# A burst of unread matmuls at the start of a DLRM tower on eight cores

## The chip, the cores and the metric

The kernel runs on the 8 cores of one Trainium2 chip, each core with its own share of the batch (256 of 2048 rows) and all tables and weights in reach. Cores 0 to 3 are one die, 4 to 7 the other. The metric is the device time in microseconds of the slowest core.

## The reference

Thirty-two embedding tables (1000 to 125000 rows of 64 floats) are looked up by `ids`; every pair of the 32 fields gives one number through its own 64x64 matrix; the 496 numbers and 16 dense values go through a small MLP. All is float32.

```python
e = jnp.stack([tbl_0[ids[:, 0]], ..., tbl_31[ids[:, 31]]], axis=1)   # 2048 x 32 x 64
row, col = np.triu_indices(32, k=1)
z = jnp.einsum('bni,oni,bno->bn', e[:, row], kernel, e[:, col])      # kernel 64 x 496 x 64
h = jnp.concatenate([z, dense_ctx], axis=1)
h = jnp.maximum(h @ W_top1 + b_top1, 0.0)                            # 512 x 512
h = jnp.maximum(h @ W_top2 + b_top2, 0.0)                            # 512 x 256
y = h @ W_top3
```

## The kernel before, in words

Each core works on 256 rows of the batch, transposed: fields and embedding dimension stand on the partitions, the batch in the free dimension. The 32 fields are taken in 16 phases of two (`ORDER`), so that one phase fills 128 partitions of `e_t[:, p, :]`.

A phase gets its two fields in one of two ways. Phases 0, 2, 4 and 6 (`LOOKUP_FIELDS`) look up small tables by matmul: the table lies in SBUF in 8 chunks (`looked_in`), VectorE makes for each chunk and field a one-hot by comparing the wanted ids with the row numbers (`one_hot_chunk`, L459), and TensorE multiplies chunk by one-hot into a PSUM bank (`look_up`, L342), both fields in one bank, one in partitions 0 to 63 and one in 64 to 127. The other phases gather rows by GpSimd's indirect DMA into `stage` (L267) and transpose them on TensorE with two transposes (`transpose_phase`, L332). In either case ScalarE copies the bank to `e_t` (L486) and half of it to `e_tail` (L488). There are two banks for this, `e_ps` and, for phases 1, 3 and 5, `z_ps`. So the lookup of phase 2 writes the bank of phase 0 and waits until both copies of phase 0 are done (L326).

The pairs are formed in items (`form`, L370): four matmuls with `k_sb` weights into one of three `t_ps` slots, which VectorE multiplies with `e_t` rows into `prod` (L453) and TensorE sums over the partitions with a selector (`sum_two`, L390). The MLP follows at the end (L395, L414, L420).

Each engine has its instructions in the order in which its block is written, and waits on semaphores. TensorE's order at the start is: lookup of phase 0, the wait for the identity, transposes of phase 1, lookup of phase 2, item 0 and so on. VectorE makes 32 one-hots (two tables), then 16 of the third, then multiplies. SyncE issues all large loads: ids, row numbers, wanted ids and table of lookup 0, identity, those of lookup 1, then the weights. An fp32 matmul of the program appears as two passes in the trace, each a weight load and a matmul.

`h1_sb` is written by the MLP's first layer at the very end and read by nothing before it. `t_ps` slot 0 is first written by item 0, with a start flag.

Of the kernel before, what the change touches and what calls it, by code (L numbers as in the profile page):

```python
# [21 lines left out]
H1_BLOCKS, H2_BLOCKS = H1 // 128, H2 // 128  # L22

T_SLOTS = 3
PROD_SLOTS = 8
Z_BANK_PHASES = (1, 3, 5)

# [119 lines left out]
def dlrm_tower(nc, ids, lookup_ids, lookup_rows, tables, lookup_tables, k_phases, k_tails, w1, b1, w2, b2, w3, dense,  # L147
               sel_in, ident_in, y_out):
    ctx = ExitStack()
    with ctx:  # L150
# [6 lines left out]
        def sem(name):  # L157
            return ctx.enter_context(nc.semaphore(name))
# [11 lines left out]
        e_tail = sb("e_tail", [128, TAILS, N])  # L170
        prod = sb("prod", [128, PROD_SLOTS // 2, 4, 2, N])

# [14 lines left out]
        h1_sb = sb("h1_sb", [128, H1_BLOCKS, N])  # L187
# [5 lines left out]

        t_ps = psum("t_ps", [128, T_SLOTS, 4, N])

# [2 lines left out]

        ident_loaded = sem("ident_loaded")
        sel_loaded = sem("sel_loaded")  # L200
        idx_loaded = sem("idx_loaded")
        rows_loaded = sem("rows_loaded")
        wanted_loaded = [sem(f"wanted_loaded{p}") for p in LOOKUP_PHASES]
# [32 lines left out]
        def prod_slot(i):  # L236
            return prod[:, i // 2 % (PROD_SLOTS // 2), :, i % 2, :]

# [13 lines left out]
        @block.gpsimd  # L252
        def _(pool):
            nc.gpsimd.memset(dense_sb[:], 0.0).then_inc(dense_zeroed, 1)
            pool.wait_ge(idx_loaded, 16)
            for p in range(PHASES):
                if p in LOOKUP_PHASES:
                    continue
                for field in range(2):
                    if p >= 8:  # L260

                        pool.wait_ge(items_formed, gather_after(p, field))
                    elif p >= 5:
                        pool.wait_ge(e_t_ready, p - 3 + field)
                    for sub in range(SUBS):
                        column = (p * 2 + field) * SUBS + sub
                        pool.indirect_dma_start(  # L267
                            stage[:, p, sub, field, :], None, tables[2 * p + field],
                            bass.IndirectOffsetOnAxis(
                                ap=idx[:, column:column + 1].bitcast(U32), axis=0),  # L270
                        ).then_inc(gathered[p], 16)
            for n, i in enumerate(POOL_ITEMS):
                pool.wait_ge(items_summed, i // 2 * 2 - PROD_SLOTS + 2)
                pool.wait_ge(items_copied, n + 1)
                nc.gpsimd.tensor_tensor(  # L275
                    by_pairs(prod_slot(i)), by_pairs(t_sb[:]), rows_of(i), ALU.mult
                ).then_inc(pool_multiplied, 1)
# [41 lines left out]

        @block.tensor  # L320
        def _(pe):
            def transpose_phase(p):

                before = p - 2 if p in Z_BANK_PHASES else p - 1 if p - 1 not in Z_BANK_PHASES else p - 2
                if before >= 0:
                    pe.wait_ge(e_tail_ready, before + 1)  # L326
                if p in LOOKUP_PHASES:
                    look_up(p)
                    return
                pe.wait_ge(gathered[p], 2 * SUBS * 16)  # L330
                for sub in range(SUBS):
                    last = nc.tensor.transpose(e_out(p)[:, sub * 128:(sub + 1) * 128],  # L332
                                               stage[:, p, sub].rearrange("p f d -> p (f d)"), ident[:])
                last.then_inc(transposed, 1)

            def look_up(p):
                n = LOOKUP_PHASES.index(p)
                pe.wait_ge(lookups_loaded[n], 16)
                for j in range(LOOKUP_CHUNKS):
                    pe.wait_ge(one_hot_ready, n * LOOKUP_CHUNKS + j + 1)  # L340
                    for field, here in enumerate(HALVES):
                        last = nc.tensor.matmul(e_out(p)[here], looked_in[:, n, field, j],  # L342
                                                one_hot[n][:, j, field],
                                                start=j == 0, stop=j == LOOKUP_CHUNKS - 1)
                last.then_inc(transposed, 1)

            def form(i):
                phase, units, group = ITEM_LIST[i]
                slot = i % T_SLOTS
                pe.wait_ge(e_t_ready, phase + 1)  # L350
                if i >= T_SLOTS:

                    wait_multiplied(pe, i - T_SLOTS, items_multiplied, items_copied)
                if units is None:
# [49 lines left out]
            def mlp_end():  # L404
# [16 lines left out]
                                            start=j == 0, stop=j == H2_BLOCKS - 1)  # L421
                last.then_inc(y_formed, 1)

            look_up(0)
            pe.wait_ge(ident_loaded, 16)
            for i in range(ITEMS):
# [16 lines left out]
        @block.vector  # L443
        def _(dve):
            def multiply(i):
                if i >= PROD_SLOTS:
                    dve.wait_ge(items_summed, i // 2 * 2 - PROD_SLOTS + 2)
                if ITEM_LIST[i][1] is None:
                    dve.wait_ge(e_tail_ready, ITEM_LIST[i][0] + 1)
                else:  # L450
                    dve.wait_ge(e_t_ready, ITEM_LIST[i][0] + 1)
                dve.wait_ge(items_formed, i + 1)
                nc.vector.tensor_tensor(  # L453
                    by_pairs(prod_slot(i)), by_pairs(t_ps[:, i % T_SLOTS]), rows_of(i), ALU.mult
                ).then_inc(items_multiplied, 1)

            def one_hot_chunk(n, j):
                for field in range(2):
                    last = nc.vector.tensor_scalar(one_hot[n][:, j, field], wanted[:, n, field],  # L459
                                                   row_of[:, j:j + 1], None, ALU.is_equal)  # L460
                last.then_inc(one_hot_ready, 1)

            dve.wait_ge(rows_loaded, 16)
            for n in range(2):
                dve.wait_ge(wanted_loaded[n], 16)
                for j in range(LOOKUP_CHUNKS):
                    one_hot_chunk(n, j)
            for i in range(ITEMS):
                for n, j in one_hots_before(i):
                    if j == 0:  # L470
                        dve.wait_ge(wanted_loaded[n], 16)
                    one_hot_chunk(n, j)
                if i not in POOL_ITEMS:
                    multiply(i)

            dve.wait_ge(dense_loaded, 4 * 16)
            dve.wait_ge(items_summed, ITEMS)
            for j in range(2):
                nc.vector.tensor_tensor(z_sb[:, 2 + j, :], z_ps[:, j, :], dense_sb[:, j, :], ALU.add
                                        ).then_inc(z_stored, 1)  # L480

        @block.scalar
        def _(act):
# [6 lines left out]
            def copy_item(i):  # L490
                n = POOL_ITEMS.index(i)
                act.wait_ge(items_formed, i + 1)
                if n > 0:
                    act.wait_ge(pool_multiplied, n)
                nc.scalar.copy(t_sb[:], t_ps[:, i % T_SLOTS]).then_inc(items_copied, 1)  # L495

# [102 lines left out]
```

## Time and profile before

| | us |
|---|---|
| median of 3 runs (lowest, highest) | 144.75 (144.55, 145.71) |
| profiled execution, its own time | 145.14 |
| span of its slowest core (core 2) | 143.5 |
| spans of the eight cores | 138.2 to 143.5 |
| TensorE busy on core 2 | 126.5 (88% of the span) |
| VectorE busy on core 2 | 88.5 (62%) |

The span runs from the first to the last instruction of a core. The time of the execution is longer by what lies around it. The trace has all eight cores; unless another is named, a row is of core 2. PE is TensorE's matmuls, PEld its weight loads, DVE VectorE, ACT ScalarE, POOL GpSimd. In the first tenth of the span TensorE has no work; VectorE begins when the wanted ids have landed, and TensorE when the first table and the first one-hots are there.

### The profile page before, as it was taken

Reading aid. Unit: us, or ns where it says so; the run is one execution under the profiler, and the core shown is the slowest. Engines: PE = TensorE matmul, PEld = TensorE weight load, DVE = VectorE, ACT = ScalarE, POOL = GpSimd, SP = SyncE. Lnnn points to the kernel's source line nnn. Section 1 sums busy time; section 2 is a strip of 40 time slices with the busy share of each in tenths; the row PEclk is TensorE's granted clock in tenths of the full one; section 3 lists DMA queues with packets and bytes.
Section 4 is the critical chain, followed back from the end, with each engine's and each line's share of the span. In section 5 each row is a group of like instructions: output and inputs, shape, how many; then the busy total and the mean of one; then the engine's idle time right before and its main releaser. Section 6 shows DMA issues by size and latency. Waiting matters only on the chain.

```text
span 143.5 us, 2816 instructions; the slowest of 8 cores (138.2 to 143.5 us)
## 1 busy us (share of the span) xinstructions
PE 126.5 (88%) x964; PEld 75.8 (53%) x964; DVE 88.5 (62%) x125; ACT 18.9 (13%) x46; POOL 57.5 (40%) x56
## 2 busy tenths in 40 slices
PE   0049677959789999999999999999999999999993
PEld 0036455637443645547466484664845647446880
DVE  0089998927343968596796967969677566542000
ACT  0300312021010210201020011200104022000133
POOL 2776297737550737253524535335001451600000
PEclk9999999999968999999999999999999999999999
DMA  1899986736333526272618940110000000000000
GB/s 29 184 271 235 278 267 195 162 95 202 87 91 114 186 52 240 21 245 35 257 18 255 342 160 18 18 23 9 9 0 7 0 0 5 0 0 0 0 0 5
DMA packets 6319, 14.76 MB, mean 103 GB/s; under 512 B 2073, under 2 KB 2586, under 8 KB 6178
## 3 DMA queue, kind: packets, MB, share of 16 engines
q1 hardware_dynamic: 4768, 13.00, 30.0%
q0 software_dynamic: 1536, 1.58, 5.9%
q8 instruction: 9, 0.15, 0.4%
q14 instruction: 4, 0.03, 0.1%
q10 hardware_dynamic: 2, 0.00, 0.0%
HBM read 14.57 MB, written 0.00 MB: 102 GB/s over the span
## 4 chain that ended last, share of the span: by engine, by line
PE 84%; DVE 6%; DMA 4%; issue 2%; ACT 1%; SPq 1%; ACTq 0%; DVEq 0%
PE t_ps L370 42%; PE z_ps L390 21%; PE e_ps L342 8%; DVE prod L459 6%; PE t_ps L395 5%; DMA wanted<-lookup_ids_in 4%; PE t_ps L362 3%; PE e_ps L332 2%; PE t_ps L414 2%; ACT e_t L486 1%; PE t_ps L420 1%; PE z_ps L332 1%; ACT h_sb L503 0%; SPq L293 0%; SPq L292 0%
## 5 line engine op out<-in xcount | busy, mean ns | idle before, releaser
L453 DVE TENSOR_TENSOR prod<-t_ps,e_t 128x1024 f32<-128x1024 f32 x57 | 67.6, 1220 | 31.3 <-PE t_ps L370 28.5
L267 POOL DMA_INDIRECT stage<-table,idx x48 | 49.7, 1035 | 49.1 <-PE t_ps L370 30.6
L370 PE MATMUL t_ps<-e_t,k_sb 64*128 64x256 f32 x480 | 61.7, 395 | 4.5 <-ACT e_t L486 3.7
L370 PEld LDWEIGHTS t_ps<-e_t,k_sb 64*128 64x128 f32 x480 | 45.2, 188 | 23.7 <-issue 20.7
L390 PE MATMUL z_ps<-prod,sel 128*32 128x512 f32 x248 | 30.7, 612 | 0.0
L342 PE MATMUL e_ps<-prod,looked_in 128*64 128x256 f32 x64 | 9.4, 459 | 10.3 <-DVE prod L459 10.3
L486 ACT COPY e_t<-e_ps 128x256 f32<-128x256 f32 x13 | 4.8, 372 | 77.1 <-PE e_ps L332 41.0
L390 PEld LDWEIGHTS z_ps<-prod,sel 128*32 128x32 f32 x248 | 6.5, 111 | 15.4 <-issue 15.4
L459 DVE TENSOR_SCALAR prod<-wanted,row_of 128x256 f32<-128x256 int32 x32 | 9.4, 371 | 7.6 <-DMA wanted<-lookup_ids_in 7.6
L275 POOL TENSOR_TENSOR prod<-t_sb,e_t 128x1024 f32<-128x1024 f32 x3 | 7.1, 2372 | 17.0 <-ACT t_sb L495 17.0
L342 PEld LDWEIGHTS e_ps<-prod,looked_in 128*64 128x64 f32 x64 | 6.1, 167 | 12.9 <-issue 11.9
L459 DVE TENSOR_SCALAR k_sb<-wanted,row_of 128x256 f32<-128x256 int32 x32 | 9.0, 346 | 0.0
L395 PE MATMUL t_ps<-z_sb,w_sb 128*128 128x256 f32 x32 | 7.4, 386 | 0.0
L342 PE MATMUL e_ps<-k_sb,looked_in 128*64 128x256 f32 x64 | 7.3, 382 | 0.0
L395 PEld LDWEIGHTS t_ps<-z_sb,w_sb 128*128 128x128 f32 x32 | 5.9, 190 | 2.4 <-issue 1.7
L342 PEld LDWEIGHTS e_ps<-k_sb,looked_in 128*64 128x64 f32 x64 | 4.4, 137 | 2.7 <-issue 0.7
L495 ACT COPY t_sb<-t_ps 128x1024 f32<-128x1024 f32 x3 | 3.0, 1012 | 16.9 <-PE t_ps L370 16.9
L488 ACT COPY e_tail<-e_ps 64x256 f32<-64x256 f32 x13 | 4.8, 366 | 0.1
L503 ACT ACTIVATE h_sb<-t_ps,b_sb 128x256 f32<-128x256 f32 x6 | 2.6, 471 | 16.3 <-PE t_ps L395 14.0
L332 PE MATMUL e_ps<-ident,stage 128*128 128x128 f32 x18 | 3.9, 300 | 0.0
L332 PEld LDWEIGHTS e_ps<-ident,stage 128*128 128x128 f32 x18 | 1.8, 140 | 4.0 <-issue 4.0
L362 PE MATMUL t_ps<-e_t,k_sb 64*64 64x256 f32 x32 | 3.9, 382 | 0.0
(20 smaller groups left out, 20.7 us busy)
## 6 DMA issues: line engine op xcount, KB each, us to landing
looked_in<-lookup_table SPq DMA_DIRECT2D x4, 512.0 KB, 6.4
wanted<-lookup_ids_in SPq DMA_DIRECT2D x4, 256.0 KB, 5.6
w_sb<-w_in SPq DMA_DIRECT2D x1, 1024.0 KB
k_sb<-k_in SPq DMA_DIRECT2D x1, 960.0 KB
k_sb<-k_in SPq DMA_DIRECT2D x1, 896.0 KB
k_sb<-k_in SPq DMA_DIRECT2D x1, 832.0 KB
stage<-table,idx POOLq DMA_INDIRECT x48
k_sb<-k_in SPq DMA_DIRECT2D x1, 768.0 KB
```

The lines of the kernel that those rows point to most:

```text
L267: pool.indirect_dma_start(stage[:, p, sub, field, :], None, tables[2 * p + field], bass.IndirectOffsetOnAxis(ap=idx[:, column:column + 1]. ...
L275: nc.gpsimd.tensor_tensor(by_pairs(prod_slot(i)), by_pairs(t_sb[:]), rows_of(i), ALU.mult).then_inc(pool_multiplied, 1)
L332: last = nc.tensor.transpose(e_out(p)[:, sub * 128:(sub + 1) * 128], stage[:, p, sub].rearrange("p f d -> p (f d)"), ident[:])
L342: last = nc.tensor.matmul(e_out(p)[here], looked_in[:, n, field, j], one_hot[n][:, j, field], start=j == 0, stop=j == LOOKUP_CHUNKS - 1)
L362: last = nc.tensor.matmul(t_ps[here, slot, q, :], k_sb[rows, col:col + DIM], e_t[rows, m, :], start=q % 2 == 0, stop=q % 2 == 1)
L370: last = nc.tensor.matmul(t_ps[:, slot, 2 * a + b, :], k_sb[rows, col:col + 2 * DIM], e_t[rows, m, :], start=b == 0, stop=b == 1)
L390: last = nc.tensor.matmul(z_ps[32 * q:32 * q + 32], selector, two[:, q], start=place == 0, stop=place == 15 or i == ITEMS - 2)
L395: return nc.tensor.matmul(h1_out(n), w1_sb[:, b, n * 128:(n + 1) * 128], z_sb[:, b, :], start=starts and b == 0 and n % 2 == 0, stop=b == ...
L453: nc.vector.tensor_tensor(by_pairs(prod_slot(i)), by_pairs(t_ps[:, i % T_SLOTS]), rows_of(i), ALU.mult).then_inc(items_multiplied, 1)
L459: last = nc.vector.tensor_scalar(one_hot[n][:, j, field], wanted[:, n, field], row_of[:, j:j + 1], None, ALU.is_equal)
L486: nc.scalar.copy(e_t[:, p, :], e_out(p)).then_inc(e_t_ready, 1)
L488: nc.scalar.copy(e_tail[here, p // 2, :], e_out(p)[here]).then_inc(e_tail_ready, 1)
```

## The change

TensorE gets eight matmuls ahead of its first lookup. Their operands are the first row block of `h1_sb`, which VectorE sets to ones as its first instruction; the product goes into `t_ps` slot 0 and nobody reads it. TensorE waits for the ones, on a new semaphore. Nothing else changes.

```diff
+BUSY_MATMULS = 8
@@
+        ones_set = sem("ones_set")
@@ tensor block
+            def keep_busy():
+
+                pe.wait_ge(ones_set, 1)
+                for _ in range(BUSY_MATMULS):
+                    nc.tensor.matmul(t_ps[:, 0, 0, :], h1_sb[:, 0, 0:128], h1_sb[:, 0, :], start=True, stop=True)
+
@@
+            keep_busy()
             look_up(0)
             pe.wait_ge(ident_loaded, 16)
@@ vector block
+            nc.vector.memset(h1_sb[:, 0, :], 1.0).then_inc(ones_set, 1)
             dve.wait_ge(rows_loaded, 16)
```

TensorE's instructions at the start of the program, first before and then after (L342 of before is L351 of after, L332 is L341, L370 is L379):

```order
0 L320 UNCONDITIONAL_BRANCH
1 L342 MATMUL e_ps<-prod,looked_in 64x256 x16
2 L332 MATMUL z_ps<-ident,stage 128x128 x2
3 L342 MATMUL e_ps<-prod,looked_in 64x256 x16
4 L370 MATMUL t_ps<-e_t,k_sb 128x256 x4
```

```order
0 L323 UNCONDITIONAL_BRANCH
1 L329 MATMUL t_ps<-h_sb 128x256 x8
2 L351 MATMUL e_ps<-prod,looked_in 64x256 x16
3 L341 MATMUL z_ps<-ident,stage 128x128 x2
4 L351 MATMUL e_ps<-prod,looked_in 64x256 x16
```

Eight matmuls stand ahead of the first lookup; all that follows keeps its order.

## Rows read from the trace of the kernel before

**Rows 1.** The page: its span, and the chain's shares by engine.
```profile
span 143.5 us, 2816 instructions; the slowest of 8 cores (138.2 to 143.5 us)
...
PE 84%; DVE 6%; DMA 4%; issue 2%; ACT 1%; SPq 1%; ACTq 0%; DVEq 0%
```

**Rows 2.** Spans and mean granted clock of the cores.
```profile
core 1: 141.9 us, clock 1.000
core 2: 143.5 us, clock 0.988
core 3: 142.2 us, clock 1.000
```

**Rows 3.** Core 2 in order of time: start, length, instructions, idle before and releaser.
```profile
1.06 0.52 POOL L254 MEMSET dense_sb<- 128x512 f32 x1 [0.36 <-POOLq L533]
...
7.64 9.42 DVE L459 TENSOR_SCALAR prod<-wanted,row_of 128x256 f32<-128x256 int32 x32 [7.64 <-DMA wanted<-lookup_ids_in]
...
9.10 5.74 PE L342 MATMUL e_ps<-prod,looked_in 128*64 128x256 f32 x32 [9.10 <-DVE prod L459]
...
14.78 0.44 PE L332 MATMUL z_ps<-ident,stage 128*128 128x128 f32 x2
15.38 0.37 ACT L486 COPY e_t<-e_ps 128x256 f32<-128x256 f32 x1 [10.62 <-PE z_ps L332]
15.64 0.36 ACT L488 COPY e_tail<-e_ps 64x256 f32<-64x256 f32 x1
...
16.36 3.67 PE L342 MATMUL e_ps<-prod,looked_in 128*64 128x256 f32 x32 [1.15 <-DVE prod L459]
16.98 4.28 DVE L459 TENSOR_SCALAR k_sb<-wanted,row_of 128x256 f32<-128x256 int32 x16
...
20.86 1.13 PE L370 MATMUL t_ps<-e_t,k_sb 64*128 64x256 f32 x8 [0.82 <-ACT e_t L486]
...
22.10 1.22 DVE L453 TENSOR_TENSOR prod<-t_ps,e_t 128x1024 f32<-128x1024 f32 x1 [0.84 <-PE t_ps L370]
```

**Rows 4.** Core 2, L342: ns min/median/max, early first lookup, then the second.
```profile
L342 PE MATMUL e_ps<-prod,looked_in x18: 634/634/687, 9.1 to 12.6; 128*64 128x256 f32 x18
...
L342 PE MATMUL e_ps<-prod,looked_in x32: 379/379/430, 16.4 to 19.7; 128*64 128x256 f32 x32
```

**Rows 5.** Core 0 in order of time, TensorE and ScalarE.
```profile
7.54 5.88 PE L342 MATMUL e_ps<-prod,looked_in 128*64 128x256 f32 x32 [7.54 <-DMA looked_in<-lookup_table]
14.32 0.41 PE L332 MATMUL z_ps<-ident,stage 128*128 128x128 f32 x2 [0.91 <-DMA stage<-table,idx]
16.36 3.67 PE L342 MATMUL e_ps<-prod,looked_in 128*64 128x256 f32 x32 [1.63 <-ACT e_tail L488]
...
15.37 0.37 ACT L486 COPY e_t<-e_ps 128x256 f32<-128x256 f32 x1 [10.69 <-PE z_ps L332]
```

**Rows 6.** Core 1 in order of time, TensorE.
```profile
8.22 5.11 PE L342 MATMUL e_ps<-prod,looked_in 128*64 128x256 f32 x32 [8.22 <-DMA looked_in<-lookup_table]
15.47 0.41 PE L332 MATMUL z_ps<-ident,stage 128*128 128x128 f32 x2 [2.15 <-DMA stage<-table,idx]
16.71 3.67 PE L342 MATMUL e_ps<-prod,looked_in 128*64 128x256 f32 x32 [0.82 <-DVE prod L459]
```

**Rows 7.** Core 4 in order of time, TensorE and ScalarE.
```profile
9.87 6.12 PE L342 MATMUL e_ps<-prod,looked_in 128*64 128x256 f32 x32 [9.87 <-DMA looked_in<-lookup_table]
...
16.08 0.37 ACT L486 COPY e_t<-e_ps 128x256 f32<-128x256 f32 x1 [11.21 <-PE e_ps L342]
```

**Rows 8.** Busy time by stretch, columns as headed; first core 2, then core 0.
```profile
core 2: us, PE busy (x) PEld busy (x) DVE busy (x) ACT busy (x) POOL busy (x), PEclk, DMA share, GB/s
37.20:40.60 3.40, 2.21 (x14) 0.97 (x12) 1.02 (x2) 0.63 (x2) 0.83 (x1) 1.00 0.11 19
40.70:44.00 3.30, 3.30 (x16) 1.38 (x18) 1.92 (x2) 0.00 (x0) 1.88 (x2) 0.50 0.67 209
...
40.70:44.00 3.30, 3.30 (x28) 1.31 (x26) 1.36 (x2) 0.00 (x0) 1.23 (x2) 1.00 0.64 197
```

**Rows 9.** Costliest groups, shapes apart: busy us, mean ns of one.
```profile
L395 PE MATMUL t_ps<-z_sb,w_sb 128*128 128x256 f32 x32 | 7.4, 386 | 0.0
```

## The prediction

> **What bounds the kernel now.** I looked first at the spans by core, then at the chain that ended last, then at the first 22 us in order of time on several cores, and last at how long one matmul takes there. The slowest core (2) has a span of 143.5 us, cores 3 and 1 have 142.2 and 141.9 [rows 2]; TensorE's own work makes 84% of the chain on core 2 [rows 1]. What can still be won at the start is therefore the time until TensorE's work becomes dense, and whatever moves the end of the second lookup (20.03 on core 2) should move the end of the program, since behind it stand only ScalarE's copy of 0.4 us and TensorE again at 20.86 [rows 3].
>
> The start on core 2 [rows 3]: VectorE makes one-hots from 7.64, 32 of them in 9.42 us, so 294 ns each and 0.59 us for the two of a chunk; TensorE's first lookup runs from 9.10 for 5.74 us; two transposes end at 15.22; ScalarE copies at 15.38 and 15.64; the second lookup, which writes the same bank, waits for these copies and runs from 16.36 for 3.67 us. Both lookups are 32 passes of the same shape. Their difference is the clock: one pass of the first lookup takes 634 ns in the median at the start, one of the second 379 [rows 4]. The view prints a granted clock of 1.00 from the beginning, but the lengths contradict it: where the clock is printed as 0.50, core 2 puts 16 matmuls in 3.30 us where core 0 puts 28 at 1.00 [rows 8]. So I read the first lookup's early part as run at 1.2 GHz, and the change as an attempt to start it at 2.4 GHz.
>
> **The change part by part.** One memset on VectorE: the nearest row is GpSimd's memset of 128x512 at 1.06, 0.52 us [rows 3]; half the size gives about 0.3 us, with 0.52 as the upper bound. It lies where VectorE has nothing else until 7.64 on core 2, so it costs nothing; if that cover were gone it would cost its 0.3. TensorE waits for it (nothing but the lookups stands behind that wait) and starts at about 1.6.
>
> Eight matmuls of 128x128 by 128x256, fp32. The 16 such matmuls of the h1 step appear as 32 passes and take 7.4 us, so 231 ns a pass at full clock [rows 9]; eight matmuls are 16 passes, 3.7 us at 2.4 GHz and 7.4 at 1.2 GHz. How soon the clock rises is bounded by the first lookups: they are at half pace for something over 3 us on core 2 (18 such passes, the last starting at 12.6) [rows 4], and the 32 passes take 5.11 us on core 1, 5.88 on core 0 and 6.12 on core 4 [rows 5 to 7] where 3.67 is the full-clock time, so 1.4 to 2.5 us are lost and, at half speed, 2.9 to 4.9 us are spent at the half clock. Of the burst that gives 2.9 us at half clock (6.3 passes) and 9.7 passes at full (2.2 us), 5.1 in all, up to 4.9 us at half (10.6 passes) and 5.4 passes at full (1.2), 6.1 in all. It ends between 6.7 and 7.7 us. The earliest first lookup is core 0's at 7.54 [rows 5], so at worst it starts 0.2 us later there, which its wait of 0.91 us before the transposes swallows. The burst's own cost is zero on all cores, at most 0.2.
>
> **What the first lookup gives.** At full clock it takes 3.67 us, or as long as VectorE needs. On core 2 the 16th one-hot is ready at 7.64 + 16 x 0.294 = 12.3. The last chunk's four passes take 4 x 3.67/32 = 0.46 us, and 0.35 passes between ScalarE's copy (done at 16.00) and the second lookup's first pass, which I take for the way from any engine to TensorE; so the lookup ends at 13.1 in place of 14.84: 1.7 us earlier. On core 0 it ends at 7.54 + 3.67 = 11.2, or 2.2 earlier; on core 1 at 11.9, or 1.4 earlier; on core 4 at 13.5, or 2.4 earlier.
>
> How much of that reaches the second lookup is the question. Three things stand in the way. First the gathered rows for the transposes: on core 0 TensorE waits 0.91 us for them until 14.32, on core 1 2.15 us until 15.47 [rows 5, 6]; there an earlier end of the first lookup only lengthens a wait. Second ScalarE's first copy: on core 4 it starts at 16.08, 0.09 after the lookup's end [rows 7], but on core 0 at 15.37 although the lookup ended at 13.42 and the transposes at 14.73 [rows 5], and on core 2 0.54 after the lookup. I can't tell from the trace what holds it on this die at 15.4. If that is a fixed moment, the second lookup stays at 16.36 and the gain is zero; if the copy follows the lookup as on core 4, core 2 can start the second lookup at about 14.3. Third VectorE's 32nd one-hot at 17.06 [rows 3]: with the same 0.8 for the last chunk the second lookup can't end before 17.9, while a start at 14.3 with 3.67 would give 18.0. Core 2 gains between 0 and 2.0 us. Behind that VectorE has the third table's one-hots until 21.26 and its first product at 22.10 waits 0.84 for TensorE [rows 3]; TensorE has three product slots and the third lookup ahead of it, so this doesn't bind.
>
> **What it costs: the gap behind the first lookup.** The clock can fall as well as rise. On core 2 it fell to 0.50 at 40.7 after a stretch of 3.40 us in which TensorE was busy for 2.21 of them [rows 8]. Now the pause between the first and second lookup is 1.5 us on core 2 (14.84 to 16.36) and 2.9 on core 0, with the two transposes (0.4) in it, and the clock stays up. With a fast first lookup it becomes 3.3 us on core 2 (13.1 to 16.4), 5.1 on core 0 (11.2 to 16.36) and 4.8 on core 1 (11.9 to 16.71), if the second lookup starts where it does now, each with only 0.4 us of transposes in it. That is emptier than the stretch before the fall at 40.7. If the clock falls there, the second lookup pays what the first one pays now: 1.4 to 2.5 us, and nothing hides it, since it is on the chain. The Trainium skill, TensorE: Matmul & The Clock Gate, Part 4: PE-mode transpose, says that transposes don't count as TensorE being busy the way matmuls do; no row here separates them, and by that rule the gap would be wholly idle and the fall near certain on cores 0 and 1, where by the rows alone I call it likely. The same page in Part 1 says that the half clock is the default and activity releases it, which the 634 and 379 ns of one shape bear out.
>
> **The sums.** The profiled execution took 145.14 us with a span of 143.5, so 1.6 lie around the span; the median of the runs is 144.75, 0.4 below it. Copy held, clock kept: 143.5 - 0 = 143.5, time 145.1, in terms of the median 144.75. Copy held, clock falls: cores 0, 1 and 3 at 141.7 to 142.2 rise by 1.4 to 2.5 to 143.1 to 144.7, core 2 to 144.9 to 146.0; time from 144.7 (only core 0 or 1 is hit) to 147.6. Copy free, clock kept: core 2 at 141.5, core 3 with its longer margin no later, core 1 141.1: time 143.1, by the median 142.8. Copy free, clock falls: -2.0 + 1.4 to 2.5, so -0.6 to +0.5. The time is that of the slowest of eight cores, so a gain must come on all slow cores, while one fall is enough for a loss. I forecast a small loss inside the noise: **145.1 us**.
>
> **The rivals.** (1) No net change, 144.0 to 146.1: what the first lookup wins is waited away at the gather, the held copy and VectorE, or paid back in the second lookup. For it speak the waits on cores 0 and 1 and the three obstacles above. Chance 0.44. (2) Slower: the clock falls in the lengthened gap on the core that decides, core 2 or 3; 146.2 to 147.6, typically 146.7. It decides from the point at which the pause grows beyond what the pauses of the kernel before are. Against it: the second lookup may move up and shorten the gap (core 4's does, to about 1.5 us). Chance 0.30. (3) Faster: the copy is free and the clock stays; 142.8 to 143.3, typically 143.1. For it: die 1 shows copies that follow at once; against it: cores 0 and 1 are bound by the gather and would win 1.6 and 0.9 at most. Chance 0.22. (4) The change does nothing: the burst ends at 6.7 to 7.7, and the lookup begins at 9.10 on core 2 and 9.87 on core 4, so the clock may have fallen again; then all is as before, 144.75. Chance 0.04 as the whole story.
>
> **How the numbers follow.** A difference under 1%, 1.45 us, is about what a measurement here can't tell from none. Same has (1) and (4), 0.48; slower 0.30; faster 0.22. The likeliest case has its own range of 144.0 to 146.1. The 80% range must reach into both others: the lower end 142.9 takes in nearly all of (3), the upper end 147.0 more than half of (2), and some 0.1 stays out above and little below.
>
> **What the profile after would show.** Sixteen passes at 128x128 from about 1.6, first at the half clock, then at the full one, over by 6.7 to 7.7. First lookups of about 3.7 us on cores 0 and 1, and about 4.0 on core 2 with waits for VectorE between the passes. The transposes on cores 0 and 1 at the gather's landing as before, with a longer wait ahead of them. ScalarE's first copy on cores 0 to 3: at 15.4 still (held) or right behind the lookup (free). Second lookups with passes of 634 ns and lengths of 5 to 6 us on cores with a long gap: the loss; 3.67 everywhere: no loss. I am wrong if the second lookups begin two microseconds earlier on the slow cores and stay at 379 ns, since then the program ends two microseconds earlier; or if the start of the lookups moves because the tables land at another time.

## The result, and the profile after

| | before | after |
|---|---|---|
| median of the paired runs (15 each) | 145.60 | 146.34 |
| profiled execution, its own time | 145.14 | 145.91 |
| span of its slowest core | 143.5 (core 2) | 144.2 (core 7) |
| cores with a clock fall before or in the second lookup | 0 | 5 of 8 |

The changed kernel is 0.74% slower, ratio 1.0074 [1.0048, 1.0101], about 1.07 us. That is inside the 1% which I had called no difference, but it is a loss. The ratio compares fast executions alone (those in which neither die lags at a lower clock, 13 of the 15 after), while the two medians above are of all executions and the counts of clock falls below leave out those over 149 us.

The burst and the first lookup go as planned. Core 7 after, in order of time (start, length, instructions, idle before and releaser); it answers to [rows 3]:

```profile
1.19 0.27 DVE L474 MEMSET h_sb<- 128x256 f32 x1 [1.19 <-PEq L545]
...
1.60 6.17 PE L329 MATMUL t_ps<-h_sb 128*128 128x256 f32 x16 [1.60 <-DVE h_sb L474]
...
8.67 3.67 PE L351 MATMUL e_ps<-prod,looked_in 128*64 128x256 f32 x32 [0.89 <-DMA looked_in<-lookup_table]
...
12.30 4.54 DVE L469 TENSOR_SCALAR prod<-wanted,row_of 128x256 f32<-128x256 int32 x16 [1.73 <-issue]
...
14.93 0.41 PE L341 MATMUL z_ps<-ident,stage 128*128 128x128 f32 x2 [2.58 <-DMA stage<-table,idx]
...
15.54 0.37 ACT L498 COPY e_t<-e_ps 128x256 f32<-128x256 f32 x1 [10.79 <-PE z_ps L341]
...
16.53 5.36 PE L351 MATMUL e_ps<-prod,looked_in 128*64 128x256 f32 x32 [1.19 <-DVE prod L469]
...
22.88 1.13 PE L379 MATMUL t_ps<-e_t,k_sb 64*128 64x256 f32 x8 [0.99 <-ACT e_t L498]
```

The first lookup takes 3.67 us and is over at 12.34. Then TensorE does 0.41 us of transposes in 4.19 us, waiting first for the gathered rows and then for ScalarE's copy, which comes at 15.54 although what it copies has been ready for 3.2 us. The second lookup starts at 16.53, about where it always did, and takes 5.36 instead of 3.67. In busy time by stretch (columns as headed) the granted clock is seen to go, from 1.00 to 0.50 (2.4 to 1.2 GHz). On this core it goes not in the pause itself but just behind it, with the second lookup 0.3 us under way (a mean of 0.87 from 16.5 to 17.0, then 0.50):

```profile
core 7: us, PE busy (x) PEld busy (x) DVE busy (x) ACT busy (x) POOL busy (x), PEclk, DMA share, GB/s
12.40:14.90 2.50, 0.00 (x0) 0.01 (x1) 2.50 (x9) 0.00 (x0) 0.92 (x1) 1.00 0.93 217
14.90:16.50 1.60, 0.41 (x2) 0.20 (x3) 1.60 (x7) 0.94 (x4) 0.00 (x0) 1.00 0.96 323
16.50:18.30 1.80, 1.77 (x10) 1.32 (x12) 1.80 (x8) 0.33 (x1) 0.97 (x1) 0.60 1.10 359
18.30:22.00 3.70, 3.59 (x24) 2.33 (x20) 3.05 (x11) 0.02 (x1) 0.94 (x1) 0.73 0.96 254
```

and in the durations of single passes of the two lookups, ns min/median/max (first the first lookup, then the early part of the second); [rows 4] have it the other way round:

```profile
L351 PE MATMUL e_ps<-prod,looked_in x32: 379/379/430, 8.7 to 12.0; 128*64 128x256 f32 x32
...
L351 PE MATMUL e_ps<-prod,looked_in x21: 380/634/634, 16.5 to 20.4; 128*64 128x256 f32 x21
```

Three more cores in order of time, TensorE only. Core 1, to compare with [rows 6]: the burst has the first lookup over at 12.46, the gather is waited for until 15.56 (15.47 in before), and the clock has fallen by then (at about 15.3; the mean is 0.80 from 15.0 to 15.5).

```profile
8.76 3.71 PE L351 MATMUL e_ps<-prod,looked_in 128*64 128x256 f32 x32 [1.75 <-DVE prod L469]
...
15.56 0.66 PE L341 MATMUL z_ps<-ident,stage 128*128 128x128 f32 x2 [3.10 <-DMA stage<-table,idx]
...
16.16 4.92 PE L351 MATMUL e_ps<-prod,looked_in 128*64 128x256 f32 x32
```

Core 4 has a pause of 3.91 us behind the first lookup and keeps its clock:

```profile
8.61 3.67 PE L351 MATMUL e_ps<-prod,looked_in 128*64 128x256 f32 x32 [0.55 <-issue]
14.50 0.41 PE L341 MATMUL z_ps<-ident,stage 128*128 128x128 f32 x2 [2.22 <-issue]
16.19 3.67 PE L351 MATMUL e_ps<-prod,looked_in 128*64 128x256 f32 x32 [1.28 <-ACT e_tail L500]
```

On core 0 the fall comes between burst and first lookup, so the first lookup gains little (5.25 us against 5.88 in [rows 5]), but the pause behind it is short and the second lookup stays at 3.67:

```profile
1.61 6.15 PE L329 MATMUL t_ps<-h_sb 128*128 128x256 f32 x16 [1.61 <-DVE h_sb L474]
10.19 5.25 PE L351 MATMUL e_ps<-prod,looked_in 128*64 128x256 f32 x32 [2.43 <-DVE prod L469]
...
16.52 3.67 PE L351 MATMUL e_ps<-prod,looked_in 128*64 128x256 f32 x32 [0.72 <-DVE prod L469]
```

So the place of a fall decides what it costs: before the first lookup it was harmless on cores 0 and 5, before or at the start of the second it cost 1.25 to 2.73 us (4.92, 5.36 and 6.40 on cores 1, 7 and 3). It counts only on the die whose cores are longer. In every execution here one die has longer spans than the other (median 142.8 against 139.1 us for before); in the profile of before it is cores 0 to 3, here 4 to 7. Cores 1 and 3 fell but are not on that die, core 7 is, and so it decides. Its sum: second lookup ends at 21.89, and 122.3 us remain; with 3.67 it would have been 142.5, and core 5 with 142.8 would have been the slowest.

A fall takes about 0.012 from a core's mean clock (core 7), and one that lasts twice as long takes 0.024 and counts as two here (core 3). So the falls can be counted in every run, not only in the profiled one: on the longer die 1.16 per core after, and only 8 of 60 cores without one; the kernel before, over 33 runs of the first series of experiments, has 0.37, and 87 of 132 cores without. The count doesn't say where a fall lies, but it goes with the spans: the cores of the longer die after have a mean span of 141.9 us without a fall, 143.6 with one and 144.5 with two or more.

### The profile page after: what moved, and what is told of

It reads as the page before. It is cut to its first block, busy times and chain, and to the rows that moved or that the text cites. A ratio compares the mean times of both kernels' runs of the same rounds, so it can differ in the third digit from the quotient of the medians.

```text
span 144.2 us, 2850 instructions; the slowest of 8 cores (138.0 to 144.2 us)
## 1 busy us (share of the span) xinstructions
PE 131.2 (91%) x980; PEld 80.2 (56%) x980; DVE 88.6 (61%) x126; ACT 18.8 (13%) x46; POOL 53.5 (37%) x56
## 4 chain that ended last, share of the span: by engine, by line
PE 83%; DVE 7%; issue 4%; DMA 3%; ACT 1%; SPq 1%; ACTq 0%; DVEq 0%
PE t_ps L379 41%; PE z_ps L399 20%; PE e_ps L351 9%; DVE prod L469 6%; PE t_ps L404 5%; DMA wanted<-lookup_ids_in 3%; PE t_ps L371 3%; PE t_ps L423 2%; PE e_ps L341 2%; DVE prod L463 1%; PE t_ps L429 1%; ACT e_t L498 1%; PE z_ps L341 1%; ACT h_sb L515 0%; SPq L296 0%
## 5 line engine op out<-in xcount | busy, mean ns | idle before, releaser
L270 POOL DMA_INDIRECT stage<-table,idx x48 | 45.7, 952 | 53.7 <-PE t_ps L379 31.2
L379 PE MATMUL t_ps<-e_t,k_sb 64*128 64x256 f32 x480 | 61.3, 391 | 3.8 <-ACT e_t L498 1.9
L379 PEld LDWEIGHTS t_ps<-e_t,k_sb 64*128 64x128 f32 x480 | 44.8, 186 | 24.1 <-issue 21.0
L399 PE MATMUL z_ps<-prod,sel 128*32 128x512 f32 x248 | 29.9, 599 | 0.0
L351 PE MATMUL e_ps<-prod,looked_in 128*64 128x256 f32 x64 | 9.0, 445 | 2.1 <-DVE prod L469 1.2
L351 PEld LDWEIGHTS e_ps<-prod,looked_in 128*64 128x64 f32 x64 | 6.3, 160 | 4.6 <-issue 2.7
L351 PE MATMUL e_ps<-k_sb,looked_in 128*64 128x256 f32 x64 | 7.7, 382 | 0.6 <-issue 0.6
L329 PE MATMUL t_ps<-h_sb 128*128 128x256 f32 x16 | 6.2, 569 | 1.6 <-DVE h_sb L474 1.6
L329 PEld LDWEIGHTS t_ps<-h_sb 128*128 128x128 f32 x16 | 4.7, 303 | 2.6 <-issue 1.6
L351 PEld LDWEIGHTS e_ps<-k_sb,looked_in 128*64 128x64 f32 x64 | 4.4, 137 | 2.7 <-issue 0.7
L341 PEld LDWEIGHTS e_ps<-ident,stage 128*128 128x128 f32 x18 | 1.8, 140 | 4.0 <-issue 4.0
```

The costliest lines, as they stand in the source:

```text
L270: pool.indirect_dma_start(stage[:, p, sub, field, :], None, tables[2 * p + field], bass.IndirectOffsetOnAxis(ap=idx[:, column:column + 1]. ...
L329: nc.tensor.matmul(t_ps[:, 0, 0, :], h1_sb[:, 0, 0:128], h1_sb[:, 0, :], start=True, stop=True)
L379: last = nc.tensor.matmul(t_ps[:, slot, 2 * a + b, :], k_sb[rows, col:col + 2 * DIM], e_t[rows, m, :], start=b == 0, stop=b == 1)
L399: last = nc.tensor.matmul(z_ps[32 * q:32 * q + 32], selector, two[:, q], start=place == 0, stop=place == 15 or i == ITEMS - 2)
```

## The experiments

The edits are against the changed kernel. Before was run anew on the same chip in each series; its medians were 145.29, 145.51, 145.03 and 145.31 us. "Longer die" means the one with the longer spans; it was cores 0 to 3 in the first three series (two chips) and 4 to 7 in the fourth (a third chip).

**The memset and the wait alone.**

```diff
-BUSY_MATMULS = 8
+BUSY_MATMULS = 0
```

> The memset and TensorE's wait for it, with no matmuls. Two theories of the loss of 0.7%. Gap theory: the burst brings the first lookup forward, the pause behind it grows, the clock falls there and the second lookup runs at half clock. Burst theory: the burst or its set-up costs by itself, whatever the clock does. Both expect first lookups of 5.1 to 6.5 us and second lookups of 3.67 on all cores here; gap theory a ratio to before of 0.998 to 1.002, a burst theory that blames the memset, the semaphore or the place of the code 1.005 to 1.008.

145.15 us, ratio 0.9985 [0.9954, 1.0016]; 0.37 falls per core on the longer die. First lookups of 5.07 to 6.04 us, second ones 3.67 on all cores. Memset and wait cost nothing; what the change does, the matmuls do.

**Sixteen matmuls, up to the first lookup.**

```diff
-BUSY_MATMULS = 8
+BUSY_MATMULS = 16
```

> Sixteen matmuls in the burst in place of eight: 32 passes, over at 10.3 to 11.3 us, so the first lookup starts later than its table lands, at full clock, and ends at 14 to 15 us, about where it ends in the kernel before. Gap theory: the pause before the second lookup is back to 1 to 2 us, the clock doesn't fall there, second lookups take 3.67 on all cores, ratio to before 0.995 to 1.003 in spite of twice the dummy work. Burst theory: twice the burst is at least as bad, ratio 1.007 to 1.015.

145.45 us, ratio 1.0012 [0.998, 1.0045]; 0.41 falls. Core 2 in order of time, TensorE:

```profile
1.60 9.59 PE L329 MATMUL t_ps<-h_sb 128*128 128x256 f32 x32 [1.60 <-DVE h_sb L474]
11.12 4.14 PE L351 MATMUL e_ps<-prod,looked_in 128*64 128x256 f32 x32
15.19 0.44 PE L341 MATMUL z_ps<-ident,stage 128*128 128x128 f32 x2
16.34 3.67 PE L351 MATMUL e_ps<-prod,looked_in 128*64 128x256 f32 x32 [0.71 <-ACT e_tail L500]
```

A burst twice as long costs less than one of eight, because it delays the first lookup until it ends where it ended before (15.26 here). The pause, transposes included, is 1.1 to 2.3 us, no second lookup is slowed, and nothing is gained or lost. Dead work is free here; an early end of the first lookup is not.

**Four matmuls.**

```diff
-BUSY_MATMULS = 8
+BUSY_MATMULS = 4
```

> Four matmuls in the burst in place of eight: 8 passes, over by about 5.0 us, so some 3 to 5 us of pause before the first lookup and the clock down again by then. Gap theory, where a fall costs only in front of the second lookup: the mean clock shows more falls than in the kernel before (most of them ahead of the first lookup), first lookups take 4.5 to 6.5 us, second lookups 3.67, ratio to before 0.998 to 1.004. Burst theory (half the dummy work, half the loss), or a theory that any fall costs: 1.003 to 1.006 with second lookups late.

145.38 us, ratio 0.999 [0.9948, 1.0032], with 1.05 falls per core on the longer die, as many as in the changed kernel. But in its profile five cores fall at 7.8 to 9.2 us, in the pause between burst and first lookup. Core 0, then core 3, TensorE:

```profile
8.36 5.07 PE L351 MATMUL e_ps<-prod,looked_in 128*64 128x256 f32 x32 [3.41 <-DMA looked_in<-lookup_table]
...
16.36 3.67 PE L351 MATMUL e_ps<-prod,looked_in 128*64 128x256 f32 x32 [1.97 <-DVE prod L469]
```

```profile
7.43 3.85 PE L351 MATMUL e_ps<-prod,looked_in 128*64 128x256 f32 x32 [2.07 <-DMA looked_in<-lookup_table]
...
16.58 5.17 PE L351 MATMUL e_ps<-prod,looked_in 128*64 128x256 f32 x32 [1.82 <-DVE k_sb L469]
```

Core 0 lost its clock early and pays nothing for it. Core 3 kept it, had its quick lookup, paused for 5.30 us and paid 1.50. The number of falls is not the price; their place is. The spans say the same: on the longer die here they are 142.4 us in the mean without a fall, 142.7 with one and 142.9 with two or more, where the changed kernel has 141.9, 143.6 and 144.5.

**The pause filled.** Five more unread matmuls between the first lookup and the transposes.

```diff
+GAP_MATMULS = 5
@@
-            keep_busy()
+            keep_busy(BUSY_MATMULS)
             look_up(0)
+            keep_busy(GAP_MATMULS)
```

> The burst of eight and five more unread matmuls (10 passes, 2.3 us) behind the first lookup, ahead of the transposes. Gap theory: the pause is filled, second lookups take 3.67 us on nearly all cores, ratio to before 0.990 to 1.001, and to the changed kernel 0.985 to 0.995. Burst theory: more dummy work, ratio to before 1.007 or more, second lookups unchanged by it.

145.47 us, ratio 1.001 [0.9974, 1.0046]; 0.43 falls. The fill takes 2.4 us, and 7 of 8 second lookups take 3.67. So the loss goes (the changed kernel's interval, taken in another series, begins at 1.0048, just above the 1.0046 at which this one ends; that of its repeat below overlaps with it). The gain that the quick first lookup should then have brought does not come. Core 0 (longer die), TensorE and then ScalarE:

```profile
7.68 3.67 PE L352 MATMUL e_ps<-prod,looked_in 128*64 128x256 f32 x32
11.28 2.42 PE L330 MATMUL t_ps<-h_sb 128*128 128x256 f32 x10
...
16.29 5.36 PE L352 MATMUL e_ps<-prod,looked_in 128*64 128x256 f32 x32 [1.45 <-DVE k_sb L471]
...
15.30 0.37 ACT L500 COPY e_t<-e_ps 128x256 f32<-128x256 f32 x1 [10.55 <-PE z_ps L342]
```

The lookup was done at 11.35, the copy comes at 15.30. This is the one core whose second lookup is still slow: in spite of the fill it paused for 2.6 us more, with 0.41 us of transposes in that. On core 4, on the other die, the same copy comes at once, and the second lookup with it:

```profile
8.69 3.67 PE L352 MATMUL e_ps<-prod,looked_in 128*64 128x256 f32 x32 [1.65 <-DMA looked_in<-lookup_table]
...
14.87 3.67 PE L352 MATMUL e_ps<-prod,looked_in 128*64 128x256 f32 x32
...
12.46 0.37 ACT L500 COPY e_t<-e_ps 128x256 f32<-128x256 f32 x1 [7.72 <-PE e_ps L352]
```

The second lookup starts 1.4 us ahead of core 0's, on a die that doesn't set the time.

**The fill without the burst.** As the last, with

```diff
-BUSY_MATMULS = 8
+BUSY_MATMULS = 0
```

> No burst ahead of the first lookup, only the five unread matmuls behind it. The first lookup runs at half clock as before (5.1 to 6.5 us), the fill then stands in front of the transposes and the second lookup, which has no long pause to protect. Gap theory: second lookups 3.67 as before, begun 0 to 2 us later on the cores whose gather had landed, ratio to before 1.000 to 1.012. Burst theory: five matmuls here cost 5/8 of the burst, ratio about 1.005; so this run mainly says what the fill of the run before costs by itself.

146.34 us, ratio 1.0086 [1.0044, 1.0129]. All second lookups take 3.67, but behind a slow first lookup the fill ends at 15.7 to 18.7 and pushes the transposes and the second lookup back (starts up to 18.8). The fill needs the room that the burst makes; alone it is a loss of its own, of another kind.

**One matmul in each pause.** No burst; a single unread matmul after the first transposes and ahead of items 0, 1 and 3, where TensorE waits for a copy. The one ahead of item 3 writes a slot that is in use, so the wait for a free slot stands ahead of it, and with it ahead of the wait for the copy, on all later items.

```diff
-BUSY_MATMULS = 8
+BUSY_MATMULS = 0
+PAUSE_ITEMS = (0, 1, 3)
@@ form(i), ahead of the wait for e_t_ready
+                if i >= T_SLOTS:
+                    wait_multiplied(pe, i - T_SLOTS, items_multiplied, items_copied)
+                if i in PAUSE_ITEMS:
+                    keep_busy(1, slot)
@@ the same wait is taken out behind the wait for e_t_ready
@@ after transpose_phase(p) ahead of item 0
+                    if p == 1:
+                        keep_busy(1)
```

> The kernel before with one unread matmul (2 passes, 0.46 us) in each of four later pauses of TensorE, where it waits for ScalarE's copies (0.8 to 1.1 us each): before the second lookup, and before items 0, 1 and 3. No burst. Gap theory applied to the kernel before: its own falls of the clock, 0.37 per core of the longer die and run, lie mostly at 20 to 33 us and get fewer; each costs about 1.7 us; ratio to before 0.991 to 0.999. If the pauses are not what brings the clock down, or if unread matmuls cost by themselves: 1.000 to 1.005.

146.12 us, ratio 1.0057 [1.0016, 1.0097]. A miss: the falls nearly vanish (0.01 per core on the other die, 0.32 on the longer), and the kernel is still slower. Cores without any fall have spans of 143.0 (longer die) and 139.2 (other), against 142.2 and 138.9 before in the same series. The edit thus costs 0.3 us on the one die and 0.8 on the other. Whether the single matmuls or the wait moved for item 3 cost it, and why more on the longer die, was not found.

**All three: burst, fill and singles.**

```diff
+GAP_MATMULS = 5
+PAUSE_ITEMS = (0, 1, 3)
```

> The burst of eight, the fill of five behind the first lookup, and the four single matmuls of the run before this one. If the held first copy binds the deciding die, the burst and the fill give nothing beyond the run before: ratio to before 0.991 to 1.000. Burst theory: 1.007 or more.

146.17 us, ratio 1.0051 [1.0013, 1.0089]. All second lookups take 3.67, and yet it is slower, where 0.991 to 1.000 was expected. Spans without a fall are 142.9 against 142.2, which is about what the singles' edit cost by itself. This was meant as the better version and isn't one.

**Who is late, ScalarE or the signal?** Burst and fill as above, and three tiny copies ahead of ScalarE's first real one, each behind a wait of its own: on the burst's end, on TensorE's fourth chunk of the first lookup, on VectorE's eighth chunk.

```diff
+            act.wait_ge(burst_done, 1)
+            nc.scalar.copy(y_sb[:, 1:2], row_of[0:1, 1:2])
+            act.wait_ge(half_done, 1)
+            nc.scalar.copy(y_sb[:, 2:3], row_of[0:1, 2:3])
+            act.wait_ge(one_hot_ready, 8)
+            nc.scalar.copy(y_sb[:, 3:4], row_of[0:1, 3:4])
             copy_phase(0)
```

> The burst of eight and the fill of five, and three tiny copies more on ScalarE ahead of its first real copy: one waits for the burst's last matmul, one for the first lookup's fourth chunk, one for VectorE's 16th one-hot. It asks what holds ScalarE's first copy at about 15.3 us on the die with the longer spans. If ScalarE itself sleeps or its code is late, all three tiny copies are late too, at 15 us, or the first of them is. If semaphores from TensorE come late on that die from some moment on, the copy on the burst comes at about 8, and those on TensorE's later work late, while the one on VectorE's work is on time. On the other die all come at once: about 8, 10.5 and 12.

The median of three executions is 145.96 us. In the profiled one, on the longer die, the copy on the burst was on time (7.08 to 8.26) and the one on TensorE's fourth chunk came at 15.10 to 15.65, though the chunk was done by about 11; VectorE's stood behind it and told nothing. On the other die all were on time. The order of the probes left two readings: ScalarE held, or TensorE's signal late.

**The same with VectorE's signals first.**

```diff
-            act.wait_ge(half_done, 1)
-            nc.scalar.copy(y_sb[:, 2:3], row_of[0:1, 2:3])
-            act.wait_ge(one_hot_ready, 8)
-            nc.scalar.copy(y_sb[:, 3:4], row_of[0:1, 3:4])
+            for n, chunks in enumerate((2, 5, 8)):
+                act.wait_ge(one_hot_ready, chunks)
+                nc.scalar.copy(y_sb[:, 2 + n:3 + n], row_of[0:1, 2 + n:3 + n])
+            act.wait_ge(half_done, 1)
+            nc.scalar.copy(y_sb[:, 5:6], row_of[0:1, 5:6])
```

> The kernel with burst and fill, with five tiny ScalarE copies ahead of its first real one: on the burst's end, on VectorE's 2nd, 5th and 8th chunk of one-hots, and last on TensorE's 4th chunk of the first lookup. In the first run with such copies, on the longer die, the copy on the burst came on time (7.1 to 8.3) and the one on TensorE's chunk at 15.1 to 15.7, with the one on VectorE standing behind it. Theory A, ScalarE itself is held from about 8.3: here too all copies behind the burst's stand until 15.1 to 15.7 on the longer die, those on VectorE's 2nd and 5th chunk included, which should be due at about 8.8 and 10.6. Theory B, only the signal from TensorE's lookup is late: the three on VectorE come on time (8.8, 10.6, 12.4 within 0.3) and the one on TensorE at 15.1 to 15.7. On the other die all are on time.

One execution, 145.96 us. ScalarE in order of time, core 3 of the longer die and then core 7 of the other (L532 is the wait on VectorE, L534 the one on TensorE):

```profile
10.18 0.19 ACT L532 COPY y_sb<-row_of 1x1 f32<-1x1 f32 x1 [1.68 <-DVE prod L477]
11.92 0.19 ACT L532 COPY y_sb<-row_of 1x1 f32<-1x1 f32 x1 [1.55 <-issue]
15.54 0.19 ACT L534 COPY y_sb<-row_of 1x1 f32<-1x1 f32 x1 [3.43 <-remote]
15.74 0.37 ACT L506 COPY e_t<-e_ps 128x256 f32<-128x256 f32 x1
```

```profile
12.73 0.19 ACT L532 COPY y_sb<-row_of 1x1 f32<-1x1 f32 x1 [1.71 <-DVE prod L477]
12.83 0.18 ACT L534 COPY y_sb<-row_of 1x1 f32<-1x1 f32 x1
13.53 0.37 ACT L506 COPY e_t<-e_ps 128x256 f32<-128x256 f32 x1 [0.52 <-PE e_ps L356]
```

Theory B holds in this execution: ScalarE runs freely, VectorE's signals reach it on time, and it is the signal from TensorE's first lookup that reaches it at 15.1 to 15.6 on that die (cores 0 to 3), whenever it was sent.

**The copy made by VectorE.** Burst and fill as above, phase 0 copied between VectorE's one-hots (COPY_AFTER is 1).

```diff
                 for j in range(LOOKUP_CHUNKS):
                     one_hot_chunk(n, j)
+                    if n == 1 and j == COPY_AFTER:
+                        dve.wait_ge(transposed, 1)
+                        nc.vector.tensor_copy(e_t[:, 0, :], e_out(0)).then_inc(e_t_ready, 1)
+                        nc.vector.tensor_copy(e_tail[HALVES[0], 0, :], e_out(0)[HALVES[0]]).then_inc(e_tail_ready, 1)
@@ scalar block
-            copy_phase(0)
+            act.wait_ge(e_tail_ready, 1)
```

> Burst of eight, fill of five behind the first lookup, and the two copies of phase 0 made by VectorE between its one-hots (behind the second chunk of the second table) in place of ScalarE. Theory: the gain of the quick first lookup is lost at ScalarE's held copy; with VectorE copying at 13.0 to 13.8 the second lookup can start as soon as the transposes are through, at about 15.0 on core 0 and 16.0 on cores 1 and 3 in place of 16.4 to 16.7, stays at 3.67 and ends 0.5 to 1.2 us earlier on the longer die: ratio 0.992 to 0.997. Rival: VectorE sees TensorE's signal as late as ScalarE does (or its copies cost it 0.8 us of one-hots that the second lookup then waits for): the second lookup ends where it does now or later, ratio 1.000 to 1.005.

148.23 us (147.10 to 151.04, 8 runs) against 145.03 (143.81 to 146.27, 10 runs). The rival's mechanism held, but the loss is far above its 1.000 to 1.005. For this and the next kernel there is no ratio with an interval, so the size is rough; its sign is not in doubt, as none of the eight times reaches down to the ten of before. VectorE on core 3:

```profile
11.90 1.14 DVE L473 TENSOR_SCALAR prod<-wanted,row_of 128x256 f32<-128x256 int32 x4 [1.55 <-DMA wanted<-lookup_ids_in]
15.84 0.42 DVE L486 COPY e_t<-e_ps 128x256 f32<-128x256 f32 x1 [2.79 <-PE z_ps L344]
...
16.51 2.70 DVE L473 TENSOR_SCALAR prod<-wanted,row_of 128x256 f32<-128x256 int32 x10
```

TensorE's lookup ended at 11.89; VectorE sees that at 15.8 too, as late as ScalarE does, and now its own one-hots stand behind the wait. The lateness belongs to TensorE's signal and not to whoever waits for it. The second lookup ends at 20.10 to 20.35 on cores 0 to 2, about where it does in before, so this wait alone doesn't make the 3 us. What the profile shows besides it is a later fall of the clock on all four cores of the longer die, at 32 to 42 us (granted clock 0.50 from 33 to 39 us on core 0, 41 to 47 on core 1, 42 to 48 on core 2, 34 to 37 on core 3); in before only core 2 has one there. How VectorE's copies bring it about was not tried.

**The same without the fill.**

```diff
-            keep_busy(GAP_MATMULS)
```

> The same without the fill: burst of eight, VectorE's copies of phase 0. By the theory that the pause behind the first lookup lets the clock fall, the longer die still shows falls at 14 to 17 and second lookups of 4.9 to 6.4 us on the cores that wait for the gather (two or three of eight), falls per core near 1 and a ratio of 1.002 to 1.008, above the one with the fill. If the pause as shortened from 16.5 to about 15 is no longer long enough on most cores, falls per core drop to below 0.6 and both are alike.

147.51 us (147.34 to 149.91, 8 runs). Three cores of the longer die fall at 15.4 to 15.9, in a pause behind the first lookup of 3.7 to 4.7 us, and their second lookups take 4.99, 6.28 and 6.42 us; on the other die none does. That is as the theory of the pause has it. The expected order, this kernel above the one with the fill, did not come: 147.5 against 148.2. No price of the fall can be read off this pair, since both were slowed by VectorE's copies.

**The changed kernel once more,** beside before, on this chip; no edit.

> The changed kernel once more, beside before, on the chip of this series. Theory (the pause behind the quickened first lookup lets the clock fall on most cores): ratio 1.004 to 1.010 again, about one fall per core on both dies where before has 0.4, in the profile three to six cores with a fall between 9 and 17 us and two to four second lookups of 4.9 to 6.4 us in place of 3.67. Rival (the 0.74% was a property of the first chip or of that series): ratio within 0.998 to 1.003, falls per core as in before.

146.5 us, ratio 1.0058 [1.001, 1.0105], from five of the twelve executions; 1.22 falls per core on the longer die (5 of 44 cores without one) against 0.51 (35 of 68) for before in the same series. The loss repeats. One profile shows both halves of it, core 0 of the other die and then core 6 of the longer one, TensorE:

```profile
9.15 3.67 PE L351 MATMUL e_ps<-prod,looked_in 128*64 128x256 f32 x32 [2.37 <-DVE prod L469]
...
13.90 3.67 PE L351 MATMUL e_ps<-prod,looked_in 128*64 128x256 f32 x32 [0.71 <-DVE prod L469]
```

```profile
8.85 3.67 PE L351 MATMUL e_ps<-prod,looked_in 128*64 128x256 f32 x32 [1.05 <-DVE prod L469]
13.06 0.41 PE L341 MATMUL z_ps<-ident,stage 128*128 128x128 f32 x2 [0.54 <-issue]
16.40 5.36 PE L351 MATMUL e_ps<-prod,looked_in 128*64 128x256 f32 x32 [2.93 <-ACT e_tail L500]
```

Where TensorE's signal arrives at once, the second lookup starts 2.5 us earlier and stays quick. Where it doesn't, the pause is 3.4 to 4.7 us and three of four cores pay 1.69 to 2.12 us. Core 5, on the longer die too, paused for 3.42 us and kept its clock (second lookup 3.68), so the fall is likely there, not sure. On cores 4 and 6 the clock goes 0.5 us into the second lookup, on core 7 in the pause.

## Why the prediction was right and where it missed

The time fell into the range and the difference stayed below 1%, as forecast, but partly by luck: the case that I took as likeliest, nothing lost, is not what happened.

**The burst.** Right: 16 passes from 1.6, over at 6.80 to 8.05 (6.7 to 7.7 was predicted), free; the memset took 0.27 (0.3). On three cores it ran over by up to 0.35 us, but there no first lookup began within 0.5 us of its end.

**The first lookup.** 3.67 to 4.17 on six cores, as worked out for cores 1, 2 and 4. On cores 0 and 5 the clock fell again before it (5.25 and 5.12, where 3.67 was worked out for core 0); rival (4), that the burst's effect has worn off by then, holds on two of eight cores, and with four matmuls on five.

**The three obstacles.** The gather binds on cores 1 and 3 of after (waits of 3.10 and 2.75 us), as said of cores 0 and 1. ScalarE's held copy is real, on one die, at 15.1 to 15.9 on cores whose first lookup is over by then, in every kernel where ScalarE makes it. With the gather it was enough to take the gain away: with the clock kept up by the fill the time was that of before. How much of that is the held copy's and how much the gather's no run separates. I had left open what holds the copy; it is not ScalarE.

**The gap.** The pause behind the first lookup grew to 3.3 to 4.2 us on cores 1, 3, 4 and 7. On cores 1 and 3 the clock fell in it, on core 7 0.3 us behind its end, and the second lookup paid 1.25 to 2.73 us where 1.4 to 2.5 had been worked out. The Trainium skill, TensorE: Matmul & The Clock Gate, Part 4: PE-mode transpose, would by its rule on transposes have made the falls near certain in such a gap. The rows don't bear it out as a certainty: core 4 paused for 3.91 us with nothing but transposes in it and kept its clock. Cores 1 and 3 say nothing on it, since their clock fell at 15.3 and 14.9, ahead of their transposes at 15.56 and 15.57, when TensorE had done nothing at all for 2.8 and 2.1 us. Nor does the length of the pause decide alone: core 1 of before already paused for 3.38 us (13.33 to 16.71, [rows 6]) with the clock kept, which my sums had not counted among the pauses of before, and core 3 lost it in 3.34.

**The size.** This is the term that was mis-sized. Of "no net change" (0.44) and "slower by the fall in the gap" (0.30) I took the first as the likelier, at 0.0 to +0.35 us; measured were +1.07 and, again, +0.84 us (1.0058 of 145.31), between the two cases. I put the fall at the second lookup at nothing in the sum. It came on the core that decided, and 52 of 60 cores of the longer die show at least one fall somewhere; those at the second lookup hit one core of the deciding die in the one profile and three in the other. But a core of that die without a fall ends 1 us below the slowest of its run (142.4 against 143.5 in before), and before has falls too, at other places, which mostly set its time ([rows 8] show one on the core that decided). So a second lookup that is 1.7 us late moves the maximum of eight cores by less, by my estimate about 1. My lower bound of 144.7 for a fall on core 0 or 1 alone also left that maximum out: core 2 with 143.5 would still have set 145.1. The mechanism of rival (2) is the cause, its price smaller than the 1.45 to 2.85 us I gave it (its 146.2 to 147.6 takes in the measured 146.34 only because before came out at 145.60 in the paired runs and not at 144.75).

**Rival (3), faster,** failed at the held copy and the gather: only the die that doesn't decide could start its second lookup early.

One small thing stays open. Item 0 starts 0.99 to 1.01 us behind the second lookup's end on all cores in both profiles of the changed kernel and in that of VectorE's copy without the fill. It is 0.82 or 0.83 in before, and 0.82 to 0.85 with the memset alone, with four or 16 matmuls, and with burst and fill. These 0.17 us are not explained; if they reach the end of the program, they are part of the loss. The cores without a fall don't show it: 141.9 us in the mean after, 142.4 and 142.2 for before in the first and last series.

## What to carry to other kernels

Work that brings TensorE's clock up early is only worth as much as the next step can use, so before adding it look at what the step behind the quickened one waits for: if that is a fixed moment (a landing, a signal), the saved time becomes a pause, and the pause can cost the clock for the step that is on the path. With several cores, read the gain on the die that ends last; in the repeat the other die had its second lookup 1 to 3 us ahead of the longer one's, for nothing. Count falls by their place: those ahead of slack cost nothing.

## What the runs showed of the hardware that was not expected

**A late signal.** On one die of each profiled execution what TensorE signals at the end of the first lookup reaches ScalarE and VectorE not before 15.1 to 15.9 us, up to 4 us late, while signals of VectorE to ScalarE, and TensorE's own after the burst (6.8 to 8.3), are on time. It is the die with the longer spans: cores 0 to 3 in three series, 4 to 7 in the fourth and in the first runs of the changed kernel. Whether a die is the longer one thus goes with the chip: 0 to 3 on two chips, 4 to 7 on the third. On that die TensorE also has gaps near 37 to 40 us that the other lacks, here in before, core 2 and then core 6:

```profile
37.91 1.09 PE L370 MATMUL t_ps<-e_t,k_sb 64*128 64x256 f32 x4 [0.29 <-issue]
...
40.48 1.97 PE L370 MATMUL t_ps<-e_t,k_sb 64*128 64x256 f32 x8 [0.42 <-ACT e_t L486]
```

```profile
35.84 2.14 PE L370 MATMUL t_ps<-e_t,k_sb 64*128 64x256 f32 x16
37.91 1.92 PE L390 MATMUL z_ps<-prod,sel 128*32 128x512 f32 x16
```

What remains behind the second lookup on cores without a fall is 119.0 to 119.6 us on the other die and 121.0 to 122.9 on this one, in the kernels of the first series. The DMA rates are alike (core 0 and core 4 of before: 244 and 238 GB/s on average from 3 to 17 us, 250 and 263 from 8 to 15), so the amount of traffic doesn't explain it. The trace of a core of the longer die holds 1117 to 1342 records of semaphore updates where one of the other has 1840 to 1881, over all profiles here. Whether the signals are late for the same reason that records are missing, even whether recording them is what delays them, stays open; no experiment here runs without a record.

**The printed clock ahead of the first event** is 1.00, while passes of the burst take 634 ns in the median and 379 later (core 7 after); the length of a pass is the better witness at the start of a span:

```profile
L329 PE MATMUL t_ps<-h_sb x16: 379/634/766, 1.6 to 7.4; 128*128 128x256 f32 x16
```
